# An AdaLN block with SSM and channel mixing: h in two instructions, one product moved on PE, and clip, scale and rows moved

## The chip, the cores and the metric

The kernel runs on one core of one Trainium2 chip. The metric is the device time of one execution in microseconds (us). The engines are TensorE (PE), VectorE (DVE), ScalarE (ACT), GpSimd (POOL) and SyncE (SP, which here only starts DMAs). PEld in the profile is PE's loading of weights, which runs beside its matmuls.

## What is computed

Sixteen independent batches x of 512 tokens by 256 channels go through one transformer-like block (cut to what matters):

```python
mod = (silu(c) @ wmod)                     # six vectors per batch: sa, ca, ga, sb, cb, gb
h = layernorm(x) * (1 + ca) + sa
u, gate = split(h @ W_in.T)
b = u @ W_state.T
dt = minimum(softplus(u @ W_dt.T + b_dt), 10)
decay = exp(-dt * rate)
state[t] = decay[t] * state[t-1] + (1 - decay[t]) * b[t]      # a scan over the 512 tokens
z = (state @ W_C.T) * silu(gate) + h * D
x = x + ga * (z @ W_out.T)                 # x1 in the kernel
h = layernorm(x) * (1 + cb) + sb
xr, xk = mixes of h and h one token earlier, with mu_r, mu_k
out = x + gb * sigmoid(xr @ W_r) * (relu(xk @ W_k)**2 @ W_v)
```

## The kernel before

Everything lies with channels on the 128 partitions and 512 tokens along the free axis; 256 channels are two halves (index `i` or `c`, CH = 2), so most tiles are 128 x 1024. A float32 product is made of three fast ones: each operand x is split into a rounded part x_hi (made by ACT) and the rest x_lo = x - x_hi (made by POOL, 128x512 at a time), and PE adds w_hi x_hi + w_lo x_hi + w_hi x_lo. So for every operand of PE (h, state, z, xk, xr, k) there is a `_hi` from ACT and a `_lo` from POOL.

The 16 batches are pipelined by hand. Batches 0 to 2 begin in a written-out start; then `STEPS` runs s = 3 to 19, and in a step the engines work on four batches at once: a = s (first layer norm and the front projection of h), b = s - 1 (scan, gate, z, output projection), c = s - 2 (second layer norm and the mixing) and d = s - 3 (channel mixing: k, r, v, and the output). WHOLE = 2 is the last batch of the start, LAST = 15. Each engine has its own queue, in the order in which its block of the code issues; engines wait on semaphores named after what is done (`z_ok`, `klo_ok`, `v_ps`). A wait stops everything that stands behind it on that engine.

The order of PE in a step (L452 to L632) is: xk_hi products, dt and b of batch b, xk_lo products, transposes of x1 (L385, `token_stats`), r and gate products, y from the state (L526, L527, L536), transposes of the normalised x1 (L299), then V: k_hi (L584, L594), k_lo half 0 (L597), k_lo half 1 (L600, which signals `v_ps`), then the high part of dt for batch a (L606, L607; ahead of it waits for `hhi_ok` and for both `z_ok`), then the output projection of z_hi and z_lo (L614 to L625). All of these matmuls but y's are issued by the helper `half`, so their line in the profile is L292.

DVE in a step (L1089 to L1149): the scan (L981), the second layer norm (L930, four instructions), `modulated` (L925: h = scaled1 + offset1, one instruction of 128x1024), `gated` (L986, waits for y, then L994, z), mixing of half 0 (L964, waits for ACT's `prev`), statistics of a token tile (`ln1_rows`, L909), mixing of half 1, then L1132 (waits for `v_ps`), x1 (L960), the output (L953), `clipped` (L968), `scaled` for the next batch (L919, two instructions of 128x512, x times a scale times the row of 1/sigma), the statistics of x1 (L1000, wait for PE's L385), and `driven` (L973). The buffer scaled1 is the same memory as xn1, whose name `xn` the profile shows.

The first layer norm of batches 3 to 15 works with rows: DVE's statistics give per token a mean and a variance; POOL's `ln1_rows` (L1170 to L1179: a sum with eps, a power of -0.5, a product) makes two rows, SP writes them to memory (L235) and reads them back spread over all partitions (L240, `spread_rows`). ACT makes offset1 from the one (L674, `offsets`), DVE scaled1 from the other.

POOL in a step (L1232 to L1268): xk_lo twice, `second_scale` of batch 1 in step 3, xr_lo[0], `low_state` (state_lo, here in step 3), `ln1_rows(a + 1)`, in later steps `second_scale` (L1191, L1193, L1202), xr_lo[1], `low_state` (in later steps xr_lo[1] stands ahead of it), k_lo twice, h_lo[0], z_lo twice, h_lo[1]. The low parts of xk, xr and k have the line L1156.

ACT in a step (L770 to L871): rounded xk and xr (L700, L706), offsets, exp (L685) and, after the ReLU of k (L788, waits for PE's k), the logarithm and the second exp of the decays (L689, L694), the squares of k (L810, L822), silu (L716), `gate` (L651, r_gate, waits for `r_ps`, which PE signals behind the xr_lo[1] product), h_hi (L681), `previous` twice (L662), z_hi twice (L850), `previous` twice.

Of the kernel before, what the change touches and what calls it, by code (L numbers as in the profile page):

```python
# [10 lines left out]
ALU = mybir.AluOpType  # L11
ACT = mybir.ActivationFunctionType

P = 128
# [12 lines left out]
def adaln_block(nc, x_tok_d, x_ch_d, w_d, wmod_d, c_d, cols_d, ident_d, out_d):  # L27
    NB, C, T = x_ch_d.shape
    CH = C // P
    TT = T // P  # L30
    NS = P
    EXP_MAX = float(np.expm1(DT_MAX))

    with ExitStack() as ctx:
# [15 lines left out]
        MIX_K, MIX_R, MIX_V, OUT = 0, C, 2 * C, 3 * C  # L50
# [4 lines left out]
        wl_hi = sb("wl_hi", [P, CH, 4 * C], F32R)  # L55
# [16 lines left out]
        B_DT, A_LOG, D0, MU_R, MU_K = 0, 1, 2, 4, 6  # L72
# [5 lines left out]
        x_ch = sb("x_ch", [P, 3, CH, T])  # L78
# [7 lines left out]
        scaled1 = xn1[:].rearrange("p a b -> p (a b)").rearrange("p (c t) -> p c t", c=CH)  # L86
        rows1 = sb("rows1", [P, 2, 2, TT])
        spread_rows = sb("spread_rows", [P, 2, 2, T])
        offset1 = sb("offset1", [P, CH, T])
        scale_root = sb("scale_root", [P, CH, NB])  # L90
        scale_neg = sb("scale_neg", [P, CH, NB])
        rows1_d = nc.dram_tensor("rows1_spread", [NB, 2, T], F32).ap()
        RSTD, SHIFT = 0, 1
# [6 lines left out]
        h = sb("h", [P, 2, CH, T])  # L100
        h_hi = sb("h_hi", [P, CH, T], F32R)
        h_lo = sb("h_lo", [P, CH, T], F32R)
        dt = sb("dt", [P, T])
# [17 lines left out]
        k_lo = sb("k_lo", [P, CH, T], F32R)  # L121
# [8 lines left out]
        WHOLE, LAST = 2, NB - 1  # L130
# [3 lines left out]
        ps_front, ps_y = slot[0], slot[0]  # L134
# [49 lines left out]
        t2_ps, t3_half_ps, t3_ps, k_half_ps, k_ps, r_ps, v_half_ps, v_ps = sem("t2_ps"), sem("t3_half_ps"), sem("t3_ps"), sem("k_half_ps"), sem("k_ps"), sem("r_ps"), sem("v_half_ps"), sem("v_ps")  # L184
# [16 lines left out]
        scaled1_ok = sem("scaled1_ok")  # L201
# [3 lines left out]
        def col(j):  # L205
            return cols[:, j:j + 1]
# [4 lines left out]
        def live(k):  # L211
            return 0 <= k < NB
# [4 lines left out]
        def split(k):  # L217
            return WHOLE <= k < LAST
# [69 lines left out]
        def _(pe):  # L288
            def half(outs, w, at, x, c, first=False, last=False):

                for d, out in enumerate(outs):
                    ins = nc.tensor.matmul(out, w[:, c, at + d * P:at + (d + 1) * P], x[:, c, :], start=first, stop=last)  # L292
                return ins
# [25 lines left out]
            def v_out(k):  # L319
                return [ps_v(k)[:, d, :] for d in range(CH)]  # L320
# [131 lines left out]
            for s in STEPS:  # L452
# [142 lines left out]
                if live(d) and d < LAST - 1:  # L595
                    pe.wait_ge(klo_ok[0], d + 1)
                    half(v_out(d), wl_hi, MIX_V, k_lo, 0)  # L597
                if live(d) and d < LAST - 1 and b != LAST:
                    pe.wait_ge(klo_ok[1], d + 1)
                    half(v_out(d), wl_hi, MIX_V, k_lo, 1, last=True).then_inc(v_ps, 1)  # L600
                if live(a) and a > WHOLE:
                    pe.wait_ge(hhi_ok, a)
                    pe.wait_ge(z_ok[0], a)
# [4 lines left out]
                if live(b):  # L608
                    before(pe, tanh_ok, d + 1 if live(d) else 0)
                    if split(b):  # L610
                        if b == WHOLE:
                            pe.wait_ge(wl_lo_ok, 4)
                        pe.wait_ge(zhi_ok[0], b - WHOLE + 1)
                        half(o_out, wl_hi, OUT, z_hi, 0, first=True)  # L614
                        half(o_out, wl_lo, OUT, z_hi, 0)
                    else:
                        pe.wait_ge(z_ok[0], b + 1)
                        half(o_out, w_late, OUT, z, 0, first=True)
                if split(b):
                    pe.wait_ge(zhi_ok[1], b - WHOLE + 1)  # L620
                    half(o_out, wl_hi, OUT, z_hi, 1)
                    half(o_out, wl_lo, OUT, z_hi, 1)
                    for i in range(CH):
                        pe.wait_ge(zlo_ok[i], b - WHOLE + 1)
                        last = half(o_out, wl_hi, OUT, z_lo, i, last=(i == CH - 1))  # L625
                    last.then_inc(o_ps, 1)
                elif live(b):
                    pe.wait_ge(z_ok[1], b + 1)
                    half(o_out, w_late, OUT, z, 1, last=True).then_inc(o_ps, 1)
# [5 lines left out]
        def _(act):  # L635
# [46 lines left out]

            def exponential(k):
                act.wait_ge(dt_ps, k + 1)
                nc.scalar.activation(ps_front[:, 0, :], ps_front[:, 0, :], ACT.Exp, bias=col(B_DT)).then_inc(e_ok, 1)  # L685

            def decays(k):
                act.wait_ge(clip_ok, k + 1)
# [185 lines left out]
        def _(dve):  # L874
# [37 lines left out]
            def scaled(k):  # L912
                if k == WHOLE + 1:
                    dve.wait_ge(t1_ps, k)
                dve.wait_ge(s_row_in[k % 2], 16 * ((k - WHOLE + 1) // 2))
                dve.wait_ge(s_xc[k % 3], 16 * (k // 3 + 1))
                dve.wait_ge(root_ok, 1)
                for i in range(CH):
                    last = nc.vector.scalar_tensor_tensor(scaled1[:, i], x_ch[:, k % 3, i], scale_root[:, i, k:k + 1], spread_rows[:, k % 2, RSTD], ALU.mult, ALU.mult)  # L919
                last.then_inc(scaled1_ok, 1)  # L920

            def modulated(k):
                dve.wait_ge(offset_ok, k - WHOLE)
                dve.wait_ge(scaled1_ok, k - WHOLE)
                nc.vector.tensor_tensor(h[:, k % 2], scaled1, offset1[:], ALU.add).then_inc(h_ok, 1)  # L925

            def ln2_apply(k, tiles, done):

# [36 lines left out]

            def clipped(k):
                dve.wait_ge(e_ok, k + 1)
                nc.vector.tensor_scalar(dt[:], ps_front[:, 0, :], EXP_MAX, None, ALU.min).then_inc(clip_ok, 1)  # L968

            def driven(k):  # L970
                dve.wait_ge(decay_ok, k + 1)
# [180 lines left out]
        def _(pool):  # L1152
# [17 lines left out]
            def ln1_rows(k):  # L1170
                pool.wait_ge(st1_ok, k + 1)
                tokens = stats1[:, k % 2, 0:TT // 2, :].rearrange("p q (e s) -> p (q e) s", s=3)
                nc.gpsimd.tensor_scalar(spread1[:, k % 2, 1, :], tokens[:, :, 2], EPS * C, None, ALU.add).then_inc(row_spread_ok, 1)
                if k - 2 > WHOLE:
                    pool.wait_ge(s_row_out, 16 * (k - 2 - WHOLE))
                pool.wait_ge(row_spread_ok, k - WHOLE)
                nc.gpsimd.tensor_tensor(rows1[:, k % 2, RSTD], spread1[:, k % 2, 1, :], half_neg[:], ALU.pow).then_inc(row_rstd_ok, 1)
                pool.wait_ge(row_rstd_ok, k - WHOLE)
                nc.gpsimd.tensor_tensor(rows1[:, k % 2, SHIFT], tokens[:, :, 1], rows1[:, k % 2, RSTD], ALU.mult).then_inc(rows_ok, 1)  # L1179
# [47 lines left out]
            weight_low_part(4, OUT)  # L1227
            pool.wait_ge(wy_hi_ok, 1)
            nc.gpsimd.tensor_tensor(wy_lo[:], w_y, wy_hi[:].bitcast(F32), ALU.subtract).then_inc(wy_lo_ok, 1)
            ln1_rows(WHOLE + 2)  # L1230

            for s in STEPS:  # L1232
                a, b, c, d = s, s - 1, s - 2, s - 3
                if live(d) and d < LAST:
                    low_part(xk_lo[:, 0], xk[:, 0], xk_hi[:, 0], xkhi_ok[0], k_ps, xklo_ok[0], d)
                    low_part(xk_lo[:, 1], xk[:, 1], xk_hi[:, 1], xkhi_ok[1], k_ps, xklo_ok[1], d)
                if c == 1:
                    second_scale(c)
                if live(d):
                    low_part(xr_lo[:, 0], xr[:, 0], xr_hi[:, 0], xrhi_ok[0], r_ps, xrlo_ok[0], d)  # L1240
                if b == WHOLE:
                    low_state(b)
                if live(a + 1) and a > WHOLE + 1:
                    ln1_rows(a + 1)
                if c == LAST:
                    low_part(xr_lo[:, 1], xr[:, 1], xr_hi[:, 1], xrhi_ok[1], r_ps, xrlo_ok[1], d)
                if live(c) and c > 1:
                    second_scale(c)
                if live(d) and c != LAST:
                    low_part(xr_lo[:, 1], xr[:, 1], xr_hi[:, 1], xrhi_ok[1], r_ps, xrlo_ok[1], d)  # L1250
                if split_state(b) and b > WHOLE:
                    low_state(b)
                if live(d) and d < LAST:
                    for i in range(CH):
                        low_part(k_lo[:, i], k_act[:, i], k_hi[:, i], kact_ok, v_ps, klo_ok[i], d)
                if d == LAST:
                    pool.wait_ge(rv_ok, d + 1)
                    pool.wait_ge(s_out[d % 2], 16 * (d // 2))
                    nc.gpsimd.tensor_tensor(x2[:, d % 2, 0], rv, x1[:, d % 3, 0, :], ALU.add).then_inc(x2_ok[0], 1)
                if live(a) and a > WHOLE:  # L1260
                    low_h(a, 0)
                if split(b):
                    for i in range(CH):
                        pool.wait_ge(zhi_ok[i], b - WHOLE + 1)
                        pool.wait_ge(o_ps, b)
                        nc.gpsimd.tensor_tensor(z_lo[:, i], z[:, i], z_hi[:, i].bitcast(F32), ALU.subtract).then_inc(zlo_ok[i], 1)  # L1266
                if live(a) and a > WHOLE:
                    low_h(a, 1)  # L1268
# [37 lines left out]
```

## Time and profile before

| | us |
|---|---|
| median of 3 runs (350.26, 351.89, 352.43) | 351.89 |
| the profiled execution's own time | 350.26 |
| its span, first to last instruction | 348.5 |
| PE busy | 339.0 (97%) |
| DVE busy | 305.1 (88%) |
| ACT busy | 294.4 (84%) |
| POOL busy | 274.3 (79%) |

Times of the profile count from the start of the span. A busy time is the sum of an engine's instructions; one that had to wait for a port or an operand inside its execution shows this as a longer duration, not as idle time. Rows of the timeline merge instructions of one kind that follow each other ("x4"), and neighbours overlap a little, since an instruction's record begins before the one ahead has fully ended. TensorE's granted clock was 1.0, full speed, over the span.

### The profile page before, as it was taken

How to read it: one execution, taken by the hardware profiler on the slowest of the kernel's cores; microseconds unless marked ns; L12 is line 12 of the kernel's file. 1: busy time of each engine (PE TensorE's matmuls, PEld its weight loads, DVE VectorE, ACT ScalarE, POOL GpSimd, SP SyncE). 2: the span in 40 equal slices, each digit the busy share in tenths (PEclk: the TensorE clock that was granted, in tenths of full speed). 3: DMA queues.
4: the chain of work that ended last, by engine and by line, in shares of the span. 5: the costliest groups of instructions: out<-in, count | busy, mean ns of one | idle time of the engine just before them, and what ended most of it. 6: DMA issues, size and time to landing. Idle time of an engine off the chain costs nothing.

```text
span 348.5 us, 5204 instructions
## 1 busy us (share of the span) xinstructions
PE 339.0 (97%) x1576; PEld 265.6 (76%) x1576; DVE 305.1 (88%) x463; ACT 294.4 (84%) x396; POOL 274.3 (79%) x273
## 2 busy tenths in 40 slices
PE   7999989899999999999999999999999999999995
PEld 4666667688888888888887888888888888887764
DVE  3889779999999999999999899999999989777846
ACT  4676787989898998989898998989899998888484
POOL 2241849989899998989899898989899896966742
PEclk9999999999999999999999999999999999999999
DMA  8950531051522506151331605151230501010013
GB/s 284 407 209 27 154 121 63 1 186 55 177 67 67 176 1 191 53 183 61 124 117 45 200 2 181 62 181 62 77 104 3 181 3 60 0 63 0 0 61 122
DMA packets 18556, 36.00 MB, mean 103 GB/s; under 512 B 4960, under 2 KB 5728, under 8 KB 18400
## 3 DMA queue, kind: packets, MB, share of 16 engines
q1 hardware_dynamic: 17808, 35.19, 29.8%
q10 hardware_dynamic: 720, 0.48, 0.4%
q8 instruction: 13, 0.21, 0.3%
q14 instruction: 15, 0.12, 0.1%
HBM read 27.22 MB, written 8.44 MB: 102 GB/s over the span
## 4 chain that ended last, share of the span: by engine, by line
PE 81%; DVE 7%; issue 4%; ACT 4%; POOL 2%; DMA 1%; SPq 0%; DVEq 0%; POOLq 0%; ACTq 0%
PE slot L292 67%; PE slot L385 4%; PE slot L299 3%; PE slot L536 2%; PE slot L527 2%; PE slot L526 2%; DMA w_in<-weights_in 1%; ACT prev L662 1%; DVE xn L919 1%; DVE xn L930 1%; DVE h L925 1%; POOL rstd L1166 1%; PE slot L393 1%; PE slot L332 0%; PE slot L306 0%
## 5 line engine op out<-in xcount | busy, mean ns | idle before, releaser
L1156 POOL TENSOR_TENSOR k_lo<-k_act,k_hi 128x512 fp32r<-128x512 f32 x30 | 51.2, 1727 | 4.6 <-ACT k_act L864 4.6
L662 ACT ACTIVATE prev<-slot,mod,mix_prev 128x512 f32<-128x512 f32 x64 | 46.5, 786 | 1.0 <-PE slot L592 0.7
L1156 POOL TENSOR_TENSOR xk_lo<-xk,xk_hi 128x512 fp32r<-128x512 f32 x30 | 38.4, 1296 | 8.1 <-ACT xk_hi L700 8.1
L292 PE MATMUL slot<-h_hi,wf_hi 128*128 128x512 f32 x120 | 43.8, 405 | 0.8 <-DVE z L994 0.8
L292 PE MATMUL slot<-h_hi,wf_lo 128*128 128x512 f32 x120 | 42.3, 393 | 0.0
L1156 POOL TENSOR_TENSOR xr_lo<-xr,xr_hi 128x512 fp32r<-128x512 f32 x32 | 41.9, 1311 | 0.3 <-ACT xr_hi L706 0.3
L1212 POOL TENSOR_TENSOR h_lo<-h,h_hi 128x512 fp32r<-128x512 f32 x28 | 36.3, 1299 | 2.4 <-ACT h_hi L681 2.4
L1266 POOL TENSOR_TENSOR z_lo<-z,z_hi 128x512 fp32r<-128x512 f32 x26 | 33.2, 1298 | 4.4 <-ACT z_hi L850 4.4
L292 PE MATMUL slot<-h_lo,wf_hi 128*128 128x512 f32 x120 | 34.9, 395 | 0.0
L964 DVE SCALAR_TENSOR_TENSOR xk<-slot,mix_new,prev 128x512 f32<-128x512 f32 x32 | 23.8, 747 | 8.0 <-issue 5.6
L930 DVE TENSOR_SCALAR xn<-slot,stats,rstd 128x256 f32<-128x256 f32 x62 | 29.2, 532 | 0.0
L986 DVE TENSOR_TENSOR slot<-silu,slot 128x1024 f32<-128x1024 f32 x16 | 19.7, 1229 | 10.1 <-PE slot L536 8.6
L788 ACT ACTIVATE k_act<-slot 128x1024 f32<-128x1024 f32 x15 | 15.4, 1026 | 15.4 <-PE slot L292 15.4
L292 PEld LDWEIGHTS slot<-h_hi,wf_hi 128*128 128x128 f32 x120 | 22.4, 188 | 7.4 <-issue 2.2
L292 PEld LDWEIGHTS slot<-h_hi,wf_lo 128*128 128x128 f32 x120 | 22.5, 188 | 5.6 <-issue 0.5
L292 PEld LDWEIGHTS slot<-h_lo,wf_hi 128*128 128x128 f32 x120 | 22.5, 188 | 5.5
L964 DVE SCALAR_TENSOR_TENSOR xr<-slot,mix_new,prev 128x512 f32<-128x512 f32 x32 | 23.5, 741 | 2.6 <-ACT prev L662 2.6
L1000 DVE BATCH_NORM_STATS2 stats<-slot 128x6 f32<-128x512 f32 x32 | 20.7, 690 | 5.1 <-PE slot L385 3.8
L651 ACT ACTIVATE r_gate<-slot 128x1024 f32<-128x1024 f32 x15 | 15.4, 1025 | 11.2 <-PE slot L292 11.2
L960 DVE SCALAR_TENSOR_TENSOR x<-slot,mod,x_ch 128x512 f32<-128x512 f32 x32 | 22.5, 744 | 1.3 <-PE slot L292 1.3
L994 DVE SCALAR_TENSOR_TENSOR z<-h,cols,slot 128x512 f32<-128x512 f32 x32 | 22.5, 745 | 0.6
L700 ACT CAST xk_hi<-xk 128x512 fp32r<-128x512 f32 x30 | 18.9, 629 | 3.9 <-DVE xk L964 3.9
(161 smaller groups left out, 983.9 us busy)
## 6 DMA issues: line engine op xcount, KB each, us to landing
x_ch<-x_ch_in SPq DMA_DIRECT2D x16, 512.0 KB, 4.5
x_tok<-x_tok_in SPq DMA_DIRECT2D x15, 512.0 KB, 5.8
x_out<-wmod SPq DMA_DIRECT2D x15, 512.0 KB, 3.3
spread_rows<-rows_spread SPq DMA_DIRECT2D x13, 512.0 KB, 3.8
wmod<-wmod_in SPq DMA_DIRECT2D x1, 1024.0 KB, 8.6
w_in<-weights_in SPq DMA_DIRECT2D x1, 1024.0 KB, 11.3
w_in<-weights_in SPq DMA_DIRECT2D x1, 512.0 KB, 4.6
wmod<-wmod_in SPq DMA_DIRECT2D x1, 512.0 KB, 5.5
```

What stands on the lines that cost most here:

```text
L292: ins = nc.tensor.matmul(out, w[:, c, at + d * P:at + (d + 1) * P], x[:, c, :], start=first, stop=last)
L662: return nc.scalar.activation(prev[:, mix, i, 1:T + 1], ps_n[:, i, :], ACT.Identity, bias=mod_at(SHIFT2 + i, k), scale=mix_prev[:, mix, i, ...
L700: nc.scalar.copy(xk_hi[:, i], xk[:, i]).then_inc(xkhi_ok[i], 1)
L930: last = nc.vector.tensor_scalar(xn2[:, t, :], ps_x1(k)[:, t, :], mean2(k)[:, t:t + 1], rstd2[:, k % 2, t:t + 1], ALU.subtract, ALU.mult)
L960: nc.vector.scalar_tensor_tensor(x1[:, k % 3, i, :], ps_o(k)[:, i, :], mod_at(GATE1 + i, k), x_ch[:, k % 3, i, :], ALU.mult, ALU.add).then ...
L964: nc.vector.scalar_tensor_tensor(x[:, i, :], ps_n[:, i, :], mix_now[:, mix, i, k:k + 1], prev[:, mix, i, 0:T], ALU.mult, ALU.add).then_inc ...
L986: nc.vector.tensor_tensor(ps_y[:], silu[:], ps_y[:], ALU.mult).then_inc(yg_ok, 1)
L994: nc.vector.scalar_tensor_tensor(z[:, i, :], h[:, k % 2, i, :], col(D0 + i), ps_y[:, i, :], ALU.mult, ALU.add).then_inc(z_ok[i], 1)
L1000: last = nc.vector.bn_stats(stats2[:, k % 2, q], ps_x1(k)[:, 2 * q:2 * q + 2, :].rearrange("p t c -> p c t"))
L1156: nc.gpsimd.tensor_tensor(lo, x, hi.bitcast(F32), ALU.subtract).then_inc(done, 1)
L1212: nc.gpsimd.tensor_tensor(h_lo[:, i], h[:, k % 2, i], h_hi[:, i].bitcast(F32), ALU.subtract).then_inc(hlo_ok[i], 1)
L1266: nc.gpsimd.tensor_tensor(z_lo[:, i], z[:, i], z_hi[:, i].bitcast(F32), ALU.subtract).then_inc(zlo_ok[i], 1)
```

## The change

Five edits:

1. On PE, the product with the second half of k_lo (L598 to L600), which ends V and signals `v_ps`, moves behind the high part of dt for batch a (four matmuls) and the first four matmuls of the output projection.
2. ACT's first exp writes to the SBUF tile dt and no longer back to PSUM; `clipped` reads dt in place of PSUM.
3. `scaled` becomes one instruction of 128x1024 that multiplies x only by the row of 1/sigma; DVE no longer waits for `root_ok` there.
4. `modulated` becomes two instructions of 128x512, which multiply by the scale and add offset1.
5. On POOL, `ln1_rows(4)` moves from ahead of the loop into step 3, behind `low_state`.

```diff
--- before.py
+++ after.py
@@ -595,9 +595,6 @@
                 if live(d) and d < LAST - 1:
                     pe.wait_ge(klo_ok[0], d + 1)
                     half(v_out(d), wl_hi, MIX_V, k_lo, 0)
-                if live(d) and d < LAST - 1 and b != LAST:
-                    pe.wait_ge(klo_ok[1], d + 1)
-                    half(v_out(d), wl_hi, MIX_V, k_lo, 1, last=True).then_inc(v_ps, 1)
                 if live(a) and a > WHOLE:
                     pe.wait_ge(hhi_ok, a)
                     pe.wait_ge(z_ok[0], a)
@@ -616,6 +613,9 @@
                     else:
                         pe.wait_ge(z_ok[0], b + 1)
                         half(o_out, w_late, OUT, z, 0, first=True)
+                if live(d) and d < LAST - 1 and b != LAST:
+                    pe.wait_ge(klo_ok[1], d + 1)
+                    half(v_out(d), wl_hi, MIX_V, k_lo, 1, last=True).then_inc(v_ps, 1)
                 if split(b):
                     pe.wait_ge(zhi_ok[1], b - WHOLE + 1)
                     half(o_out, wl_hi, OUT, z_hi, 1)
@@ -682,7 +682,7 @@
 
             def exponential(k):
                 act.wait_ge(dt_ps, k + 1)
-                nc.scalar.activation(ps_front[:, 0, :], ps_front[:, 0, :], ACT.Exp, bias=col(B_DT)).then_inc(e_ok, 1)
+                nc.scalar.activation(dt[:], ps_front[:, 0, :], ACT.Exp, bias=col(B_DT)).then_inc(e_ok, 1)
 
             def decays(k):
                 act.wait_ge(clip_ok, k + 1)
@@ -914,15 +914,14 @@
                     dve.wait_ge(t1_ps, k)
                 dve.wait_ge(s_row_in[k % 2], 16 * ((k - WHOLE + 1) // 2))
                 dve.wait_ge(s_xc[k % 3], 16 * (k // 3 + 1))
-                dve.wait_ge(root_ok, 1)
-                for i in range(CH):
-                    last = nc.vector.scalar_tensor_tensor(scaled1[:, i], x_ch[:, k % 3, i], scale_root[:, i, k:k + 1], spread_rows[:, k % 2, RSTD], ALU.mult, ALU.mult)
-                last.then_inc(scaled1_ok, 1)
+                nc.vector.tensor_tensor(scaled1, x_ch[:, k % 3], spread_rows[:, k % 2, RSTD:RSTD + 1].to_broadcast([P, CH, T]), ALU.mult).then_inc(scaled1_ok, 1)
 
             def modulated(k):
                 dve.wait_ge(offset_ok, k - WHOLE)
                 dve.wait_ge(scaled1_ok, k - WHOLE)
-                nc.vector.tensor_tensor(h[:, k % 2], scaled1, offset1[:], ALU.add).then_inc(h_ok, 1)
+                for i in range(CH):
+                    last = nc.vector.scalar_tensor_tensor(h[:, k % 2, i], scaled1[:, i], scale_root[:, i, k:k + 1], offset1[:, i], ALU.mult, ALU.add)
+                last.then_inc(h_ok, 1)
 
             def ln2_apply(k, tiles, done):
 
@@ -965,7 +964,7 @@
 
             def clipped(k):
                 dve.wait_ge(e_ok, k + 1)
-                nc.vector.tensor_scalar(dt[:], ps_front[:, 0, :], EXP_MAX, None, ALU.min).then_inc(clip_ok, 1)
+                nc.vector.tensor_scalar(dt[:], dt[:], EXP_MAX, None, ALU.min).then_inc(clip_ok, 1)
 
             def driven(k):
                 dve.wait_ge(decay_ok, k + 1)
@@ -1227,7 +1226,6 @@
             weight_low_part(4, OUT)
             pool.wait_ge(wy_hi_ok, 1)
             nc.gpsimd.tensor_tensor(wy_lo[:], w_y, wy_hi[:].bitcast(F32), ALU.subtract).then_inc(wy_lo_ok, 1)
-            ln1_rows(WHOLE + 2)
 
             for s in STEPS:
                 a, b, c, d = s, s - 1, s - 2, s - 3
@@ -1240,7 +1238,7 @@
                     low_part(xr_lo[:, 0], xr[:, 0], xr_hi[:, 0], xrhi_ok[0], r_ps, xrlo_ok[0], d)
                 if b == WHOLE:
                     low_state(b)
-                if live(a + 1) and a > WHOLE + 1:
+                if live(a + 1):
                     ln1_rows(a + 1)
                 if c == LAST:
                     low_part(xr_lo[:, 1], xr[:, 1], xr_hi[:, 1], xrhi_ok[1], r_ps, xrlo_ok[1], d)
```

## Rows read from the trace of the kernel before

**Rows 1.** Waits of PE, whole span: us in total, times, longest us.

```profile
PE slot L292 <- POOL k_lo L1156: 0.9, 1, 0.9
PE slot L292 <- DVE z L994: 0.8, 1, 0.8
```

**Rows 2.** Timeline of PE, a steady step: start us, us, engine, line, out<-in, count.

```profile
111.55 1.03 PE L385 MATMUL slot<-ident,x 128*128 128x128 f32 x8
...
122.13 1.10 PE L292 MATMUL slot<-k_lo,wl_hi 128*128 128x512 f32 x4
123.06 0.40 PE L292 MATMUL slot<-h_hi,wf_hi 128*128 128x512 f32 x1
```

**Rows 3.** Timeline of DVE in the same step; brackets: idle before, and releaser.

```profile
112.62 1.30 DVE L1000 BATCH_NORM_STATS2 stats<-slot 128x6 f32<-128x512 f32 x2
...
117.48 1.56 DVE L925 TENSOR_TENSOR h<-xn,offset 128x1024 f32<-128x1024 f32 x1
119.59 1.23 DVE L986 TENSOR_TENSOR slot<-silu,slot 128x1024 f32<-128x1024 f32 x1 [0.55 <-PE slot L536]
120.85 1.41 DVE L994 SCALAR_TENSOR_TENSOR z<-h,cols,slot 128x512 f32<-128x512 f32 x2
```

**Rows 4.** Timeline of POOL in the same step, short windows.

```profile
117.92 2.26 POOL L1156 TENSOR_TENSOR k_lo<-k_act,k_hi 128x512 fp32r<-128x512 f32 x1
...
120.15 1.29 POOL L1156 TENSOR_TENSOR k_lo<-k_act,k_hi 128x512 fp32r<-128x512 f32 x1
```

**Rows 5.** Timeline of DVE around step 3, short windows.

```profile
55.57 0.86 DVE L919 SCALAR_TENSOR_TENSOR xn<-x_ch,scale_root,spread_rows 128x512 f32<-128x512 f32 x1
...
56.35 1.77 DVE L919 SCALAR_TENSOR_TENSOR xn<-x_ch,scale_root,spread_rows 128x512 f32<-128x512 f32 x1
...
58.22 2.13 DVE L925 TENSOR_TENSOR h<-xn,offset 128x1024 f32<-128x1024 f32 x1
...
61.52 1.41 DVE L994 SCALAR_TENSOR_TENSOR z<-h,cols,slot 128x512 f32<-128x512 f32 x2
```

**Rows 6.** Timeline of POOL in the same stretch.

```profile
55.84 1.73 POOL L1156 TENSOR_TENSOR xr_lo<-xr,xr_hi 128x512 fp32r<-128x512 f32 x1
...
57.55 1.72 POOL L1156 TENSOR_TENSOR k_lo<-k_act,k_hi 128x512 fp32r<-128x512 f32 x1
```

**Rows 7.** Timeline of PE, step 3 and the start of step 4.

```profile
57.62 0.74 PE L292 MATMUL slot<-xr_lo,wl_hi 128*128 128x512 f32 x2
...
63.08 0.47 PE L292 MATMUL slot<-h_hi,wf_hi 128*128 128x512 f32 x1 [0.80 <-DVE z L994]
...
66.99 0.71 PE L292 MATMUL slot<-xk_hi,wl_hi 128*128 128x512 f32 x2
```

**Rows 8.** Timeline of ACT, step 3.

```profile
58.40 1.03 ACT L651 ACTIVATE r_gate<-slot 128x1024 f32<-128x1024 f32 x1 [0.92 <-PE slot L292]
60.38 1.05 ACT L681 CAST h_hi<-h 128x1024 fp32r<-128x1024 f32 x1 [0.96 <-DVE h L925]
...
62.67 1.14 ACT L850 CAST z_hi<-z 128x512 fp32r<-128x512 f32 x2
```

**Rows 9.** Timeline of POOL: rows ahead of the loop, and in step 4.

```profile
43.08 0.23 POOL L1173 TENSOR_SCALAR spread<-stats 128x4 f32<-128x4 f32 x1 [0.39 <-DVE stats L909]
43.39 1.03 POOL L1177 TENSOR_TENSOR rows<-spread,half_neg 128x4 f32<-128x4 f32 x1
...
71.40 1.49 POOL L1177 TENSOR_TENSOR rows<-spread,half_neg 128x4 f32<-128x4 f32 x1
```

**Rows 10.** Groups by line: count | busy, mean ns | idle before, releaser.

```profile
L968 DVE TENSOR_SCALAR dt<-slot 128x512 f32<-128x512 f32 x16 | 11.1, 691 | 1.3 <-ACT slot L685 0.3
...
L788 ACT ACTIVATE k_act<-slot 128x1024 f32<-128x1024 f32 x15 | 15.4, 1026 | 15.4 <-PE slot L292 15.4
```

**Rows 11.** Waits of SP's queue: us in total, times, longest.

```profile
SPq L240 <- DMA rows_spread<-rows: 46.7, 13, 4.7
```

**Rows 12.** The page's DMA issues: count, KB each, median us to landing.

```profile
spread_rows<-rows_spread SPq DMA_DIRECT2D x13, 512.0 KB, 3.8
```

## The prediction

> **What bounds the kernel now.** I read the table of waits of TensorE (PE) first, then one step of the loop on each engine in the timeline. PE is busy nearly the whole span, and what it waited for is a short list, all of it in the start, in step 3 (the first step of the loop) or in the tail; the two waits that this change touches stand in [rows 1], both in step 3. From step 5 on PE has no gap in the timeline. So a saving on VectorE (DVE), ScalarE (ACT) or GpSimd (POOL) buys nothing in the repeated steps. What matters is whether something that PE needs now comes too late. Two things count:
>
> PE's operand z. The transposes of x1 end at 111.55 + 1.03 = 112.58 and the DVE statistics start at 112.62 [rows 2, 3]; from there DVE works in one chain through the scan and the normalisation to h (L925, ends 119.04), has 0.55 us of air in which it waits for y, and makes z, done at 120.85 + 1.41 = 122.26. PE asks for z at 123.06, after its four k_lo matmuls [rows 2, 3]. So z is 0.80 us early, and the air before y is worth 0.55 more.
>
> The two engines that share SBUF. h is written by one DVE instruction with both inputs in SBUF. It starts at 117.48 and lasts 1.56 us, the first k_lo subtraction of POOL lasts 2.26 and the second 1.29 [rows 3, 4]. The rows fit only if one waits for the other: h waits 0.48 for POOL's state_lo, over when k_lo starts (about 117.96), and runs 1.08; k_lo waits for h and ends 1.14 after it. Step 3 shows the same with short instructions: the first L919 ends at 56.43, POOL's xr_lo, asked for at 55.84, ends 1.14 later at 57.57, and the second L919, started at 56.35, lasts 1.77 and ends 0.55 after xr_lo [rows 5, 6]. Then k_lo ends 1.15 after that (59.27) and L925 1.08 after k_lo (60.35). They alternate instruction by instruction.
>
> **The change, part by part.**
>
> *h as two instructions (L925 becomes two of L919's kind), steps 4 to 15.* The first half starts at 117.48, waits until 117.96 and ends 0.55 later, 118.51. k_lo, asked for at 117.92, gets in and ends 1.15 later, 119.66. The second half ends 0.55 after that, 120.21, where the single instruction ended at 119.04: 1.17 us later. The second k_lo ends 1.15 later at 121.36 (now 121.44), so POOL loses nothing. L986 starts 0.08 before h ends, at 120.13 in place of 119.59: 0.54 later, as y's 0.55 of air is used up. z is done at 122.26 + 0.54 = 122.80. PE starts 0.15 after z ends (step 3: 61.52 + 1.41 = 62.93 to 63.08 [rows 5, 7]), here at 122.95. In the old order that is still before 123.06, so this edit alone costs nothing in the steady steps.
>
> The two bounds of this edit: if POOL doesn't get in between the halves, h ends at about 117.96 + 0.55 + 0.78 = 119.29 (0.78 at most, 56.35 - 55.57, is from one such instruction to the next), y's 0.55 of air covers the difference and nothing is lost; if POOL won both times, h would wait for one more 1.25 us. What the row shows is an interleaving, though in one case only [rows 5, 6]. The Trainium skill, "SBUF — State Buffer", section "Who interferes with whom", makes it a rule: whoever issues first has the shared pair for the whole instruction and the other fully blocks, and it counts DVE instructions with two SBUF inputs against GpSimd ones that read SBUF. By that rule the pair is given back between the halves; the page would put the sum where I put it, and a pair held over both halves is the second rival below. It raises my chance for the first.
>
> *The last two k_lo matmuls of V (L600) behind dt and the first o matmuls.* This adds no work. PE's four k_lo matmuls take 123.06 - 122.13 = 0.93 us [rows 2], two 0.47. PE now asks for z at 123.06 - 0.47 = 122.59 or 122.60, and gets it at 122.95: it stands 0.35 us. Its first matmul after a wait lasts 0.47 and not 0.40 [rows 2, 7]: 0.42 together. The matmuls behind are full work, so nothing gives this back: t2 of the next step comes 0.42 later, and DVE's statistics hang on t2 [rows 2, 3]. The loop is closed, and each of the 12 steps pays: 12 x 0.42 = 5.0 us. v_ps comes later by eight matmuls (8 x 0.23 = 1.9 us) and the stall. Behind it wait DVE's L1132 and then the rest of DVE's queue; but DVE asks for it only behind all four mixing instructions and the next statistics, later than that, so 0 (were it late, DVE's end of the step would be late by the difference, and x1 with it). k_lo's second half now has 1.9 us more of time, which it needs in step 3 alone, where PE waited 0.9 for it [rows 1]. Bounds of the stall per step: 0 (z 0.35 earlier than worked out) to 0.8 (0.35 and three more latencies of 0.15). I take the value that the rows give, as each of its pieces is seen in one.
>
> *scaled as one instruction, exp and clip over SBUF.* L919's two instructions become one of 1024 elements (1.08 unblocked, as L925, up to 1.56 [rows 3]) and the clip (0.69 with a PSUM source [rows 10]) may only get shorter. Both lie ahead of the statistics, which wait for PE's t2, and the logarithm behind the clip is queued on ACT behind the ReLU that waits 15.4 us in all for PE [rows 10]: worth nothing. If that cover were gone the clip would cost or give at most its 0.69. The new instruction holds POOL's power (1.49 beside L919, where it is 1.03 in the start [rows 9]) for some 0.5 more; POOL is idle behind it until DVE's statistics, and if it were not, k_lo would be 0.5 late with 1.9 to spare. So 0.
>
> *ln1_rows(4) on POOL, in step 3.* Today it starts at 43.08, in idle time [rows 9]. It moves behind state_lo, ahead of xr_lo[1], k_lo and h_lo. xr_lo[1] is waited for by PE at 57.62 [rows 7], ahead of all V matmuls. DVE: the single scaled instruction ends at 55.88 + 1.08 = 56.96; the halves of h go from 57.05 to 58.45 (POOL's power didn't hold up the second L919). POOL: its first small operation is blocked until 57.0, the power until the first half ends (57.8), and ends 0.9 to 1.0 later, 58.7; the product ends 58.96; xr_lo[1] ends 60.27 where it was 57.57. PE takes it at 60.32 (now 57.62); so ACT's r_gate goes from 58.40 to 61.10 and h_hi, queued behind it, to 62.03 (60.38 now). ACT's z_hi follows h_hi by 2.29 and goes from 62.67 to 64.32 [rows 8]; so do the two "previous" instructions between them, and with these DVE's mixing and PE's 66.99 [rows 7]: 1.65 later, 68.64. PE's own stalls of 0.9 and 0.8 [rows 1] are gone by then, inside this sum. The spread of these rows over the partitions starts at 59.0; 46.7/13 = 3.6 us for the write [rows 11] and 3.8 for the read [rows 12] bring it to 66.4 (67.5 with the longest wait, 4.7), and ACT's offsets ask for it at 67.2. Take 1.6. Bounds: 0.3 (nothing of it blocked: rows done by 57.6, xr_lo 1.3 late in place of 2.7) and 2.5 (the spread late as well).
>
> Sum: 5.0 + 1.6 = 6.6. The profiled execution took 350.26 (span 348.5), so 356.9. It is the lowest of the three runs shown; on their median, 351.89, it would be 358.5, which is why the range reaches further up.
>
> **Rivals.**
> 1. *DVE keeps the pair over both halves of h.* For: only one interleaving of such a pair is in the trace. Against: it is clean, and the POOL rows fit to 0.02. Then the steady steps cost nothing and step 3's 1.6 stays: 351.9.
> 2. *Not slower: step 3 gains and nothing is lost later.* In step 3 L919 and L925 now take from 55.57 to 60.35 against POOL; rewritten, h could be done by 58.45, and PE's stalls of 0.9 and 0.8 go. It decides at xr_lo[1]: if POOL delivers it by 57.6, ACT's h_hi and the rest come about 1.0 us sooner, and if z also is there at 122.6 the steady steps are free: 349.3. Against: ln1_rows stands ahead of xr_lo[1] in POOL's own order, and z would have to come 0.35 earlier than the rows give.
> 3. *POOL wins both times.* h ends 1.25 later still, PE stands some 1.6 a step: 350.26 + 12 x 1.7 + 1.6 = 372. Against: in every steady step DVE, asking first, got in ahead of k_lo (2.26 and 1.29 in [rows 4]; 12 such pairs).
> 4. *The moved matmuls do what they are there for*: z is early enough, PE only sees less waiting. That is rival 2's steady part with step 3's loss: 351.9 again.
>
> **How the numbers follow.** Forecast 0.56 (its own range 354.5 to 360); rivals 1 and 4 together 0.24; rival 2 0.13; rival 3 0.05; other 0.02. A measurement of this kernel tells about 1% from no change, 3.5 us; the forecast falls under that where the stall is below 0.16 a step, some 0.04 of its chance (then with the 0.37 of rivals 1, 2 and 4 within 1%). Slower by over 1%: 0.52 + 0.05 + 0.02 = 0.59; within: 0.38; faster by over 1%: 0.03, as PE's full steps leave little to win. The range 350.3 to 361.0 leaves out rival 2, rival 3 and little else.
>
> **What would show it.** Right: in the steady steps two h instructions on DVE, the second of 1.7 to 1.8 us with a k_lo between; L986 without idle time; PE waiting on DVE's z some 0.3 to 0.4 us in 12 steps, the loop longer by as much; k_lo rows of 1.7 and 1.7 in place of 2.26 and 1.29; in step 3 PE waiting about 2.7 us for xr_lo. Wrong: a second half of 0.74 us, or PE in the steady steps without a wait, or xr_lo[1] of step 3 done before 58.

## The result and the profile after

The changed kernel took 357.37 us (median of 4 runs, 356.93 to 357.61) where the kernel before took 351.88 beside it: ratio 1.0165, 95% interval 1.014 to 1.019, so 1.4 to 1.9% slower. The forecast was 356.9. The profiled execution took 357.46, with a span of 355.7 (before: 350.26 and 348.5).

PE's transposes of x1 (L385) come as one group of eight for each batch, and the starts of these groups cut the span into the same four parts in both traces. Batch 1's group is the last thing of PE's written-out start, batch 2's stands in step 4, and the last of the twelve loops ends with batch 14's, the last but one:

| part, us | before | after | difference |
|---|---|---|---|
| start of the span to batch 1's L385 | 48.15 | 48.57 | +0.42 |
| batch 1's to batch 2's L385 (step 3) | 23.58 | 25.35 | +1.77 |
| the 12 loops behind | 238.30 | 243.27 | +4.97 |
| the rest (tail) | 38.47 | 38.51 | +0.04 |
| span | 348.5 | 355.7 | +7.2 |

The 0.42 in the first part is no effect that can be told from chance: over the traces of all the kernels here whose order in the start is that of before or of the change, it lies between 47.81 and 49.05.

**A steady step.** Timeline of PE in the changed kernel (start, duration):

```profile
114.48 1.03 PE L385 MATMUL slot<-ident,x 128*128 128x128 f32 x8
...
125.06 0.62 PE L292 MATMUL slot<-k_lo,wl_hi 128*128 128x512 f32 x2
125.86 0.47 PE L292 MATMUL slot<-h_hi,wf_hi 128*128 128x512 f32 x1 [0.18 <-DVE z L993]
...
127.79 0.63 PE L292 MATMUL slot<-k_lo,wl_hi 128*128 128x512 f32 x2
...
134.76 1.03 PE L385 MATMUL slot<-ident,x 128*128 128x128 f32 x8
```

and DVE's in the same step:

```profile
115.55 1.29 DVE L999 BATCH_NORM_STATS2 stats<-slot 128x6 f32<-128x512 f32 x2 [0.68 <-PE slot L385]
...
120.41 1.02 DVE L923 SCALAR_TENSOR_TENSOR h<-xn,scale_root,offset 128x512 f32<-128x512 f32 x1
...
121.36 1.78 DVE L923 SCALAR_TENSOR_TENSOR h<-xn,scale_root,offset 128x512 f32<-128x512 f32 x1
...
123.06 1.22 DVE L985 TENSOR_TENSOR slot<-silu,slot 128x1024 f32<-128x1024 f32 x1
124.31 1.41 DVE L993 SCALAR_TENSOR_TENSOR z<-h,cols,slot 128x512 f32<-128x512 f32 x2
```

and POOL's, the two k_lo:

```profile
120.83 1.75 POOL L1155 TENSOR_TENSOR k_lo<-k_act,k_hi 128x512 fp32r<-128x512 f32 x1
...
122.55 1.74 POOL L1155 TENSOR_TENSOR k_lo<-k_act,k_hi 128x512 fp32r<-128x512 f32 x1
```

Against [rows 2 to 4]: the loop, L385 to L385, is 134.76 - 114.48 = 20.28 us (19.83 before). The second half of h lasts 1.78 with a k_lo inside it and h ends at 123.14, 8.66 behind the L385 start; before, 119.04 - 111.55 = 7.49. That is 1.17 later, the number worked out. What POOL and DVE take in turns is called the port here: their shared way into SBUF. The idle time in front of L986 (L985 now) is gone. z ends at 125.72 and PE starts 0.14 later. The bracket says 0.18 us, but a matmul's record lasts 0.40 and matmuls follow each other every 0.23: what PE lost is read from starts. Two matmuls from 125.06 leave the third free to start at 125.53; it starts at 125.86, 0.33 late. The two k_lo are now equally long, 1.75 and 1.74, in place of 2.26 and 1.29.

**Step 3.** The waits of PE that touch it (total, times, longest), then PE's timeline:

```profile
PE slot L292 <- POOL xr_lo L1155: 2.7, 1, 2.7
PE slot L292 <- DVE z L993: 2.2, 12, 0.2
```

```profile
60.68 0.74 PE L292 MATMUL slot<-xr_lo,wl_hi 128*128 128x512 f32 x2 [2.71 <-POOL xr_lo L1155]
...
62.61 1.05 PE L292 MATMUL slot<-k_hi,wl_hi 128*128 128x512 f32 x2
63.46 1.05 PE L292 MATMUL slot<-k_hi,wl_lo 128*128 128x512 f32 x2
...
66.05 0.62 PE L292 MATMUL slot<-z_hi,wl_hi 128*128 128x512 f32 x2
...
69.25 0.63 PE L292 MATMUL slot<-xk_hi,wl_hi 128*128 128x512 f32 x2
```

DVE's last mixing instruction of the step, for which these xk_hi products wait, in the changed kernel and in the one before:

```profile
68.02 0.74 DVE L963 SCALAR_TENSOR_TENSOR xk<-slot,mix_new,prev 128x512 f32<-128x512 f32 x1
```

```profile
66.04 0.74 DVE L964 SCALAR_TENSOR_TENSOR xk<-slot,mix_new,prev 128x512 f32<-128x512 f32 x1
```

POOL's timeline says why xr_lo came late:

```profile
56.39 1.09 POOL L1172 TENSOR_SCALAR spread<-stats 128x4 f32<-128x4 f32 x1
57.56 1.57 POOL L1176 TENSOR_TENSOR rows<-spread,half_neg 128x4 f32<-128x4 f32 x1
59.21 0.19 POOL L1178 TENSOR_TENSOR rows<-stats,rows 128x4 f32<-128x4 f32 x1
59.36 1.27 POOL L1155 TENSOR_TENSOR xr_lo<-xr,xr_hi 128x512 fp32r<-128x512 f32 x1
```

and ACT's what hangs behind it:

```profile
61.45 1.02 ACT L651 ACTIVATE r_gate<-slot 128x1024 f32<-128x1024 f32 x1 [3.55 <-PE slot L292]
62.37 1.04 ACT L681 CAST h_hi<-h 128x1024 fp32r<-128x1024 f32 x1
...
64.64 1.14 ACT L850 CAST z_hi<-z 128x512 fp32r<-128x512 f32 x2
```

A subtraction of 4 numbers per partition takes 1.09 us (0.23 in [rows 9]) because DVE holds the port, the power 1.57. PE takes xr_lo at 60.68, 12.11 behind the L385 with which this stretch begins; before it was 57.62 - 48.15 = 9.47. r_gate, h_hi and z_hi all follow [rows 8]. The two waits of [rows 1] are gone, inside a larger loss.

### The profile page after: what moved, and what is told of

The parts are those of the page before. It is cut to its first block, busy times and chain, and to the rows that moved or that the text cites. A ratio compares the mean times of both kernels' runs of the same rounds, so it can differ in the third digit from the quotient of the medians.

```text
span 355.7 us, 5203 instructions
## 1 busy us (share of the span) xinstructions
PE 343.8 (97%) x1576; PEld 267.3 (75%) x1576; DVE 311.1 (87%) x463; ACT 296.0 (83%) x396; POOL 277.5 (78%) x273
## 4 chain that ended last, share of the span: by engine, by line
PE 54%; DVE 22%; issue 12%; ACT 8%; POOL 2%; DMA 1%; DVEq 0%; SPq 0%; ACTq 0%; POOLq 0%
PE slot L292 46%; DVE h L923 9%; DVE xn L929 6%; ACT prev L662 5%; PE slot L385 4%; DVE slot L972 3%; DVE stats L999 1%; PE slot L306 1%; DMA w_in<-weights_in 1%; PE slot L332 1%; PE slot L299 1%; PE slot L393 1%; DVE state L980 0%; POOL rows L1176 0%; DVE xk L963 0%
## 5 line engine op out<-in xcount | busy, mean ns | idle before, releaser
L1155 POOL TENSOR_TENSOR k_lo<-k_act,k_hi 128x512 fp32r<-128x512 f32 x30 | 49.1, 1655 | 4.6 <-ACT k_act L864 4.6
L923 DVE SCALAR_TENSOR_TENSOR h<-xn,scale_root,offset 128x512 f32<-128x512 f32 x26 | 34.1, 1352 | 0.1
L1176 POOL TENSOR_TENSOR rows<-spread,half_neg 128x4 f32<-128x4 f32 x13 | 22.3, 1713 | 1.8
```

The lines of the kernel that those rows point to most:

```text
L923: last = nc.vector.scalar_tensor_tensor(h[:, k % 2, i], scaled1[:, i], scale_root[:, i, k:k + 1], offset1[:, i], ALU.mult, ALU.add)
L1155: nc.gpsimd.tensor_tensor(lo, x, hi.bitcast(F32), ALU.subtract).then_inc(done, 1)
```

## The experiments

All times are medians, with the ratio to the kernel before on the same chip and its 95% interval. The ratio is not the quotient of the two medians (for move_only they are 1.6 us apart, and the ratio says 1.0). "Loops" is the length of the 12 loops and "step 3" the stretch from batch 1's to batch 2's L385, as in the table above, each in one trace.

| kernel | us | ratio | loops | step 3 |
|---|---|---|---|---|
| before | 350.9 (351.9 beside the changed kernel) | | 238.30 | 23.58 |
| changed | 357.4 | 1.0165 (1.014 to 1.019) | 243.27 | 25.35 |
| klo_back | 354.0 | 1.0097 (1.007 to 1.012) | 240.07 | 25.36 |
| h_whole | 351.7 | 1.0021 (1.000 to 1.004) | 238.31 | 24.82 |
| rows_back | 356.4 | 1.0159 (1.013 to 1.019) | 243.34 | 23.78 |
| klo_wait | 352.2 | 1.0050 (1.003 to 1.007) | 238.45 | 25.61 |
| split_only | 352.6 | 1.0055 (1.004 to 1.008) | 240.21 | 23.59 |
| move_only | 352.5 | 1.0028 (1.001 to 1.005) | 238.19 | 23.81 |
| quarters | 373.1 | 1.0624 (1.060 to 1.065) | 258.68 (21.56 each) | 24.94 |
| early_swap | 348.6 | 0.9922 (0.990 to 0.994) | 238.11 | 21.45 |
| clip_only | 350.5 | 0.9993 (0.997 to 1.002) | 238.25 | 23.58 |
| rows_only | 351.9 | 1.0023 (1.001 to 1.004) | 238.22 | 25.12 |

**klo_back**: the changed kernel with the k_lo product where it was.

```diff
                     half(v_out(d), wl_hi, MIX_V, k_lo, 0)
+                if live(d) and d < LAST - 1 and b != LAST:
+                    pe.wait_ge(klo_ok[1], d + 1)
+                    half(v_out(d), wl_hi, MIX_V, k_lo, 1, last=True).then_inc(v_ps, 1)
...
-                if live(d) and d < LAST - 1 and b != LAST:
-                    pe.wait_ge(klo_ok[1], d + 1)
-                    half(v_out(d), wl_hi, MIX_V, k_lo, 1, last=True).then_inc(v_ps, 1)
```

> Changed kernel with the second k_lo product at its old place again (h still in two). Theory (a step loses only where the late z meets PE's earlier request): z is late as in the changed kernel, but PE asks for it 0.47 us later, with 0.1 us to spare; steady loop 19.84 to 19.95 us in place of 20.28, PE no wait for z, time about 352.3. Step 3 keeps its 2.7 us wait for xr_lo. Rival (h in two costs by itself, the later z delays PE whatever the order): loop stays at 20.2 or more, time 356 to 358.

The loop was 20.04, between the two theories, and the time 354.0 where 352.3 was expected. PE has no wait for z, as expected, and yet loses 0.2 a step. The loads of PE's weights in a steady step, and DVE's xk that they wait for:

```profile
127.90 0.87 PEld L292 LDWEIGHTS slot<-z_lo,wl_hi 128*128 128x128 f32 x4
129.12 0.30 PEld L292 LDWEIGHTS slot<-xk_hi,wl_hi 128*128 128x128 f32 x2 [0.35 <-issue]
```

```profile
128.20 0.74 DVE L963 SCALAR_TENSOR_TENSOR xk<-slot,mix_new,prev 128x512 f32<-128x512 f32 x1
```

The same load in the kernel before:

```profile
126.62 0.30 PEld L292 LDWEIGHTS slot<-xk_hi,wl_hi 128*128 128x128 f32 x2 [0.15 <-issue]
```

xk ends at 128.94 and the weights behind its waits are loaded at 129.12, with a gap of 0.35 ahead of them; before, the same gap is 0.15. The difference, 0.20, is the step's loss. So a later z costs through a second way: DVE's four mixing instructions stand behind it, and PE waits for the last of them (L472, L473). split_only (below) tests that.

**h_whole**: the changed kernel with `scaled` and `modulated` as before (edits 3 and 4 undone).

```diff
-                nc.vector.tensor_tensor(scaled1, x_ch[:, k % 3], spread_rows[:, k % 2, RSTD:RSTD + 1].to_broadcast([P, CH, T]), ALU.mult).then_inc(scaled1_ok, 1)
+                dve.wait_ge(root_ok, 1)
+                for i in range(CH):
+                    last = nc.vector.scalar_tensor_tensor(scaled1[:, i], x_ch[:, k % 3, i], scale_root[:, i, k:k + 1], spread_rows[:, k % 2, RSTD], ALU.mult, ALU.mult)
+                last.then_inc(scaled1_ok, 1)
...
+                nc.vector.tensor_tensor(h[:, k % 2], scaled1, offset1[:], ALU.add).then_inc(h_ok, 1)
```

> Changed kernel with scaled in two and h in one instruction again; k_lo product and rows stay moved. Theory: z comes 0.54 us sooner than in the changed kernel and is there when PE asks; loop 19.84, no wait for z in the steady steps, time about 352.3. Rival (the moved k_lo product costs by itself, through the later v_ps or the order of PE): loop 20.2 or more, time 356 to 358.

As the theory said: 238.31 for the loops, what they are in the kernel before, and 351.65 for the whole where it gave 352.3. The loops' whole loss needs edits 3 and 4 (klo_wait and quarters below show that it is h in two and not the single `scaled`); the moved product adds to it only where z is late.

**rows_back**: the changed kernel with ln1_rows(4) ahead of the loop.

```diff
+            ln1_rows(WHOLE + 2)
...
-                if live(a + 1):
+                if live(a + 1) and a > WHOLE + 1:
                     ln1_rows(a + 1)
```

> Changed kernel with ln1_rows(4) ahead of the loop again. Theory: loop stays 20.28 (12 waits for z of 0.35 us); in step 3 POOL's xr_lo[1] is late by some 0.5 us only (it waits for the single scaled instruction) in place of 2.7, PE's first wait for xr_lo falls under 1 us, and the time falls by about 1.3, to 356.1. Rival (step 3 does not matter, its wait is absorbed by later ones): time stays at 357.4 within 0.3.

As the theory said, PE waits only 0.6 for xr_lo and the loops don't change; step 3 falls by 1.57 to 23.78. The time was 356.4 where 356.1 was expected. How much of the 1.57 the time gives back is not settled by these few executions: by the medians it is 1.0, by the two ratios 0.2, and their intervals allow both.

**klo_wait**: the changed kernel with a wait more.

```diff
+                if live(a) and a > WHOLE:
+                    pool.wait_ge(h_ok, a + 1)
                 if live(d) and d < LAST:
                     for i in range(CH):
                         low_part(k_lo[:, i], k_act[:, i], k_hi[:, i], kact_ok, v_ps, klo_ok[i], d)
```

> Changed kernel with one wait added: POOL starts k_lo only when h of batch a is complete, so that nothing gets in between the two halves of h. Theory (the port that the two engines take in turns is the cause of the later z): h ends 0.7 after its first half, about 1.2 us sooner than in the changed kernel; DVE has its 0.5 us of idle time before y again; both k_lo last 1.29; PE has no wait for z; loop 19.84, time about 352.4, about 5 us less though a wait was added. Rival (h in two instructions is itself slower, the port has no part): loop stays over 20.2, time 357 or more, as POOL is also later.

DVE and POOL in a steady step:

```profile
119.19 1.69 DVE L923 SCALAR_TENSOR_TENSOR h<-xn,scale_root,offset 128x512 f32<-128x512 f32 x2
121.30 1.23 DVE L985 TENSOR_TENSOR slot<-silu,slot 128x1024 f32<-128x1024 f32 x1 [0.42 <-PE slot L536]
```

```profile
120.96 2.54 POOL L1155 TENSOR_TENSOR k_lo<-k_act,k_hi 128x512 fp32r<-128x512 f32 x2 [1.29 <-DVE h L923]
```

Both halves of h take 1.69 and not 2.73, though POOL stands idle 1.29 us for it, and the loops fall by 4.82 us. The time is 352.2, as expected. The port is the cause: the same two DVE instructions, with nothing of POOL between them, cost the loops 0.15 us in all.

**quarters**: the changed kernel with h in four instructions.

```diff
                 for i in range(CH):
-                    last = nc.vector.scalar_tensor_tensor(h[:, k % 2, i], scaled1[:, i], scale_root[:, i, k:k + 1], offset1[:, i], ALU.mult, ALU.add)
+                    for q in quarter:
+                        last = nc.vector.scalar_tensor_tensor(h[:, k % 2, i, q], scaled1[:, i, q], scale_root[:, i, k:k + 1], offset1[:, i, q], ALU.mult, ALU.add)
```

> Changed kernel with h in four instructions of 128x256. Theory (DVE and POOL take the port in turns, one instruction each): between the first and second and between the second and third quarter a k_lo gets in; h ends 0.28 + 1.15 + 0.28 + 1.15 + 0.3 + 0.35 after state_lo, 1.2 to 1.3 us later than in the changed kernel; PE's wait for z grows by that in each of 12 steps: loop 21.5, time about 372. Rival (the cost is in the number of instructions, each with its fixed part of 0.1 to 0.2): loop 20.4 to 20.7, time 359 to 362.

DVE in a steady step, the first two quarters and what follows h:

```profile
122.26 0.77 DVE L924 SCALAR_TENSOR_TENSOR h<-xn,scale_root,offset 128x256 f32<-128x256 f32 x1
...
122.95 1.51 DVE L924 SCALAR_TENSOR_TENSOR h<-xn,scale_root,offset 128x256 f32<-128x256 f32 x1
...
126.20 1.22 DVE L986 TENSOR_TENSOR slot<-silu,slot 128x1024 f32<-128x1024 f32 x1
```

The row of DVE's second quarter holds POOL's first k_lo; another is in the third (the four take 4.03). 373.1 and loops of 21.56: the dose has the effect that the theory gave (372), and the rival's 359 to 362 is out.

**split_only** and **move_only**: the kernel before with edits 3 and 4, and with edit 1 alone (the diffs are those parts of the change).

> Kernel before with the scaled and h edits alone (scaled one instruction, h two). The prediction on record says nothing is lost in the steady steps. The trace of klo_back (loop 20.04) says otherwise: DVE's mixing starts 0.2 us later behind the later z, and PE's xk_hi weights wait for xk. Theory now: loop 20.04, first steady weights of xk_hi start 0.15 to 0.2 behind the end of xk, 12 x 0.20 = 2.4 us, step 3 about as before, so 353.3. Rival (the prediction's): loop 19.84, time within 1 us of before.

> Kernel before with the moved k_lo product alone. Theory: z of the single h is there when PE asks 0.47 us earlier, so the loop stays at 19.84; in step 3 PE's wait for k_lo goes but the one for z grows by as much, and two matmuls follow; time within 0.6 us of before. Rival (PE's new order costs by itself): loop 20.0 or more, 2 to 5 us slower.

split_only lost 1.91 in the loops (240.21), 0.16 a step in the mean (0.2 in ten steps and nothing in the last two), by the same gap of 0.35 ahead of xk's weights as klo_back: xk ends at 126.65 + 0.74 = 127.39 there and they are loaded at 127.58. The prediction's "costs nothing in the steady steps" is wrong by that. The expected 353.3 was 0.7 too high. move_only's loops are free (238.19), and PE's wait for z in step 3 grows to 2.4; its ratio, 1.0028, is 1.0 us where at most 0.6 was expected, and its one trace, with 0.23 more in step 3 and nothing in the loops, has not all of it. The rest goes with the clock (last section).

**rows_only** and **clip_only**: the kernel before with edit 5, and with edit 2 alone.

> Kernel before with ln1_rows(4) in step 3 alone. Theory: xr_lo[1] of step 3 comes 2 to 2.5 us later, PE waits 2.2 for it, h(3) is done 2 us sooner; the loop stays 19.84 and the step from the first to the second x1 transposes grows from 23.58 to about 24.7: about 1.0 us slower than before, 351.9; granted clock at half for some 2 to 3 us behind the wait. Rival (the wait is made up by the two waits that go, 0.9 and 0.8): no slower than before.

> Kernel before with exp and clip over SBUF alone. Theory: clip falls from 0.69 to 0.42 us (0.56 where POOL's xr_lo holds the port), exp grows by 0.03, and neither is on PE's path: loop 19.84, time within 0.6 us of before. Rival (the shorter clip brings the scan and z forward and saves 0.2 a step in some steps): 1 us or more faster.

rows_only: step 3 grows by 1.54 to 25.12, more than the 24.7 expected, PE waits 2.2 for xr_lo, and the time grows by 1.0 by the medians (ratio 1.0023, 0.8). clip_only: the clip falls from 0.69 to 0.56 in the median (0.42 at the shortest, 0.89 at the longest), and the time doesn't move.

**early_swap**: the kernel before, with the port conflict of step 3 taken out by the order of DVE. scaled and h of batch 3 go into DVE's idle time ahead of the first mixing, and in step 3 alone ACT makes h_hi ahead of r_gate.

```diff
             ln1_rows(4)
+            dve.wait_ge(h_ok, WHOLE + 1)
+            scaled(WHOLE + 1)
+            modulated(WHOLE + 1)
             mixing(0, 0)
...
             normalised(1)
-            scaled(WHOLE + 1)
-            modulated(WHOLE + 1)
...
+                if a == WHOLE + 1:
+                    rounded_h(a)
                 if live(d) and c < LAST:
                     gate(d)
...
-                if live(a) and a > WHOLE:
+                if live(a) and a > WHOLE + 1:
                     rounded_h(a)
```

> Kernel before, with scaled and h of batch 3 made ahead of the first mixing, in DVE's idle 2.4 us around 43 to 45, and in step 3 ACT's h_hi ahead of r_gate. No instruction is added. Theory: h(3) no longer meets POOL's xr_lo and k_lo in step 3, z(3) is done by 59.7 in place of 62.9, PE's waits of 0.9 and 0.8 in step 3 go, at the price of 0.3 in the first mixing; loop stays 19.84; about 1.5 us faster than before, 349.3. Rival (step 3 is bound by POOL's chain, not by DVE's h): the same time as before.

348.6 where 349.3 was expected, ratio 0.9922: faster than both kernels, by 2.3 us against before. DVE, h and later z of batch 3:

```profile
45.54 1.23 DVE L927 TENSOR_TENSOR h<-xn,offset 128x1024 f32<-128x1024 f32 x1
...
59.29 1.41 DVE L996 SCALAR_TENSOR_TENSOR z<-h,cols,slot 128x512 f32<-128x512 f32 x2
```

h takes 1.23 with POOL quiet and not 2.13 [rows 5], z ends at 60.70, and step 3 falls from 23.58 to 21.45. The stretch ahead of it, where the two instructions now stand, is the longest of all traces (49.46 against 47.81 to 49.05). How much of the gain is ACT's swap was not tried.

## Why the prediction was right

**The steady steps, 12 x 0.42 = 5.0: measured 4.97.** Every time in the chain holds to 0.03: h 1.17 later, z to PE 0.14 (0.15), PE's stall 0.33 (0.35), the loop longer by 0.45 in the step shown. klo_wait and quarters show the mechanism, in both directions. (What the prediction calls its second rival there, a pair held over both halves, is the first of its list; both runs are against it.)

**What is wrong in it:** the step "this edit alone costs nothing in the steady steps". h in two, with the single `scaled`, costs 0.16 a step in the mean (split_only), in klo_back 0.15 (240.07 against 238.30 over 12). The prediction followed z to the dt matmuls, which had 0.1 to spare, and not to DVE's mixing queued behind z and PE's wait for xk, which before had none: the gap of 0.15 ahead of xk's weights was in the trace of before. The sum was right nonetheless, because in the changed kernel PE is already 0.42 late at z and so asks for xk late enough. So the share of the moved product is 243.27 - 240.07 = 3.2 us and not all of 5.0. In h_whole and klo_wait, where z is early, there is no such loss.

**Step 3, 1.6: measured 1.77.** xr_lo[1] was worked out to be 2.70 late and was 12.11 - 9.47 = 2.64 late. Behind it the prediction had PE's xk_hi products 1.65 later. Counted from L385, the xk that they wait for ends 1.56 later (68.76 - 48.57 = 20.19, before 66.78 - 48.15 = 18.63). In the kernel before they start 0.21 behind its end, at 66.99; here that would be 68.97, and they start at 69.25. The other 0.28 the prediction had not: PE ran the V matmuls at half tempo (last section). The rest of what these matmuls lost lies under waits for z_hi and xk that PE would have had. Undoing the move alone gives back 1.57 of it (rows_back); making it alone costs 1.54 (rows_only).

**Clip, exp, single scaled: 0.** clip_only 0.9993. No run has the single `scaled` by itself. In the steady step shown, DVE's idle time ahead of the statistics grew from nothing to 0.68: what the three saved on DVE stands there, as a wait for PE.

**The time.** That 356.9 lies only 0.5 under the measured 357.37 is in part luck. The 6.6 were put on the lowest run of before; on the median of the three they give 358.5. The two kernels beside each other, four executions each, are 5.5 us apart. Against the 60 executions of the kernel before in the later measurements (medians 350.87 to 350.91) the changed kernel is 6.5 slower, and in the traces step 3 and the loops together are 6.74 longer. The difference of the two profiled executions, 7.2, holds 0.42 that no edit made, and a drop of the clock that the one of before hasn't (last section).

## What to carry to other kernels

Where DVE and POOL both read two SBUF operands, cutting a DVE instruction in two is not neutral: each cut is a place where a queued POOL instruction gets in, and the result comes later by its whole length (1.17 us here with one cut; with three cuts two got in, as two were queued). How much of that the kernel pays depends on the slack behind it: 0.42 a step here, 0.16 with the old order of PE. Look for pairs of rows that are too long by each other's length, and before cutting, ask what POOL has queued; a wait that keeps POOL out can be worth more than it costs. And when an operand gets later, follow all that is queued behind its producer, not only its first reader: a slack of 0.1 us in one and none in another are both to be had from the trace.

## What had not been expected of the hardware

Behind the wait for xr_lo the granted clock fell. Busy time by microsecond in the changed kernel (length, then busy time and count of PE, PEld, DVE, ACT and POOL; granted clock; DMA share, GB/s):

```profile
60.00:61.00 1.00, 0.32 (x1) 0.30 (x2) 0.96 (x3) 0.00 (x0) 1.00 (x2) 1.00 0.15 4
61.00:62.00 1.00, 1.00 (x5) 0.80 (x4) 0.49 (x1) 0.55 (x1) 1.00 (x2) 0.83 0.00 0
62.00:63.00 1.00, 1.00 (x3) 0.75 (x3) 0.00 (x0) 1.00 (x2) 1.00 (x1) 0.50 0.31 49
63.00:64.00 1.00, 1.00 (x4) 0.77 (x3) 0.00 (x0) 1.00 (x3) 0.62 (x2) 0.50 0.95 328
64.00:65.00 1.00, 1.00 (x4) 0.81 (x3) 0.15 (x1) 1.00 (x3) 0.77 (x1) 0.50 0.42 148
65.00:66.00 1.00, 1.00 (x5) 0.81 (x5) 1.00 (x2) 1.00 (x3) 0.66 (x1) 0.96 0.00 0
```

PE stood still from 58 to 60.7; from about 61.7 to 65.1 the clock is at its lower level (0.50), 1.2 of 2.4 GHz, and two matmuls take 0.85 us in place of 0.47. The traces of klo_back and klo_wait (waits of 2.7 us) and of rows_only and h_whole (2.2 us) have the same behind the wait at the same place; that of move_only, with 2.4 us of waiting for z, keeps 1.00.

The Trainium skill, "TensorE: Matmul & The Clock Gate", section "Part 1: The HAM clock gate (the "warmup" mystery)", says that the gate passes either half of the pulses or all, and nothing between. The rows agree: 0.50 or 1.00, with 0.83 and 0.96 only where a change falls inside the microsecond.

It is not fixed by the kernel. The mean granted clock of most executions is 1.00 (0.998 and over) or about 0.995 (0.993 to 0.995), and 0.5 x 3.4 us of half clock in 350 is just that 0.005. A few have 0.99 (0.988 to 0.990), and these are slower still. Medians of the executions by that mean, with their number:

| kernel | at 1.00 | at 0.995 | difference | at 0.99 |
|---|---|---|---|---|
| before (beside move_only) | 350.73 (16) | 351.74 (7) | +1.0 | |
| move_only | 350.87 (3) | 352.60 (7) | +1.7 | |
| split_only | 352.53 (8) | 354.84 (2) | +2.3 | |
| clip_only | 350.41 (7) | 351.54 (2) | +1.1 | 353.89 (1) |
| rows_only | 351.86 (1) | 351.99 (9) | +0.1 | |
| h_whole | 351.70 (4) | 351.40 (5) | -0.3 | 353.88 (1) |
| changed | 356.93 (7) | 357.45 (11) | +0.5 | 358.69 (3) |

So the executions of the kernel before with the lower mean, 7 of 23, are 1.0 us longer; where in the span their clock falls no trace shows, as the one of before has no fall. In the changed kernel most of the price, about 4 x (0.85 - 0.47) = 1.5 us of matmuls, lies under PE's waits for z_hi and xk; 0.5 is left by the medians, 0.28 in the trace. It also bears on move_only's 1.0 us: the time is that of before (350.87 and 350.73) in the three executions in which the clock stays up, its trace is of such an execution, and what the median measures is that the clock falls in 7 of 10 and not in 7 of 23. That the longer wait for z makes it fall more often is likely, with 10 executions it is not shown.

The other surprise is small: a POOL instruction on 4 elements per partition is held up by DVE's as one on 512 is (1.09 us for one of 0.23).
